# A fused transformer-and-convolution chain: gate stored by column, head sums inverted by log and exponential, image 1's attended products placed later, relus of two images on two engines

### Which function is being tuned?

```python
x = x + dwconv3x3(x, lpu_w)                       # "local": nine taps
qkv = windows(roll(x)) @ qkv_w.T                  # 8x8 windows, 16 heads of 8
bias = 16 * sigmoid((hard_swish(table @ cpb_w1.T) @ cpb_w2.T)[rel])   # table: 15x15 offsets
attn = softmax(scale * qn @ kn.T + bias + mask, axis=1)   # over the 16 HEADS
x = rs1 * x + LN(out_proj(attn @ v))              # x2
h = x2 @ pw1.T ; h = h + dwconv3x3(h, dw_w)       # 4 chunks of 128 channels
x3 = rs2 * x2 + LN((srs * relu(h)**2 + srb) @ pw2.T)
# adder block: shift conv (weights rounded to powers of two), then -sum|p - w|, three times
x4 = relu(bn3(adder3(shift3(a2))) + x3),  a2 = relu(bn2(adder2(...)))
# then two more attention-like blocks that start from x4
```

### What does the change do?

The gate (hard swish of the 15 x 15 offsets) is stored by column, so that eight table products read it in place; the expanded copy is gone (`gate[:, SIDE * x:SIDE * x + WS * SIDE]`). Of image 1's nine local taps, two move from TensorE to VectorE. The head sums are added up one by one; the reciprocal becomes exp(-ln) on ScalarE. Image 1's attended products move behind hidden(0) and the first dense taps, and TensorE's order in dense changes. Two ninths of the second fused weight are made by VectorE. Image 1's relus ahead of t3 and for x4 go to VectorE. Small products that fold constants move behind shift3, and warm-up products are fewer.

```diff
-DENSE_CUTS, HIDDEN_CUT, DEPTH_CUTS = (4, 6), 2, (3, 5)
+DENSE_CUTS, SPREAD_CUTS, DEPTH_CUTS = (4, 7), (2, 6), (3, 5)
 NORM2_CUTS, LATE_CUTS, SHIFT_CUT = (4, 7), (6, 8), 5
 AHEAD, HALVES, HALVES_FIRST, GATHER_FIRST = 4, (12, 7), (6, 4), 8
 SECOND = (0, 2, 3, 1)
-SPANS_ACT = 5
+LOCAL_FIRST = 1
+LOCAL_PE = 7
+FUSE_POOL = 7
...
-        def expand(eng, lo, hi):
-
-            base = gate[:, :]
-            return eng(spans[:, lo:hi], bass.AP(base.tensor, base.offset + lo, [list(base.ap[0]), [1, hi - lo], [1, WS], [SIDE, SIDE]]))
...
+            def fuse(m, n):
+                pool.tensor_tensor(ffw[:, m, 0:n], ffw[:, m, 0:n], pw1[:, C * m:C * m + C].unsqueeze(1).to_broadcast([C, n, C]), ALU.mult).then_inc(ffw_pool, 1)
...
+            fuse(0, TAPS)
+            pool.wait_ge(ready_act, 2)
             pool.wait_ge(sums_dve, 1)
-            centre(1)
-            fuse(1)
+            fuse(1, FUSE_POOL)
...
-            act.wait_ge(gate_dve, 1)
-            expand(act.copy, 0, SPANS_ACT).then_inc(spans_act, 1)
...
-            act.wait_ge(lpu_pe, 1)
-            act.copy(x1[:, 1, 0:PX], PB[:, 7, 0:PX]).then_inc(x1_act, 1)
-            act.copy(x1[:, 1, PX:PX + SHIFT], PB[:, 7, 0:SHIFT]).then_inc(x1_act, 1)
...
+            act.wait_ge(dw_in[1], 16)
+            act.activation(ffw[:, 1, CENTRE], ffw[:, 1, CENTRE], ACT.Identity, bias=one).then_inc(ready_act, 1)
             act.wait_ge(ffn_in, 16)
             act.activation(wo_mean[:, :], wo, ACT.Copy, scale=1.0 / C)
             act.wait_ge(depth_in, 16)
             for m in range(HC):
-                act.activation(pw2m[:, m], pw2[:, m], ACT.Copy, scale=-1.0 / C, accum_out=pw2_mean[:, m:m + 1]).then_inc(pw2_act, 1)
-            act.wait_ge(pw2_act, HC)
+                own.mark(act.activation(pw2m[:, m], pw2[:, m], ACT.Copy, scale=-1.0 / C, accum_out=pw2_mean[:, m:m + 1]))
+
+            def inverse_sums(b):
+                act.wait_ge(sums_dve, b + 1)
+                own.link(act.activation(rsum[:, b], rsum[:, b], ACT.Ln))
+                act.activation(rsum[:, b], rsum[:, b], ACT.Exp, scale=-1.0).then_inc(rsum_act, 1)
+
+            inverse_sums(0)
+            own.wait()
             for m in range(HC):
                 act.activation(pw2m[:, m], pw2[:, m], ACT.Identity, bias=pw2_mean[:, m:m + 1]).then_inc(pw2m_act, 1)
+            exps(1)
             act.wait_ge(pw2m_act, HC)
             act.activation(pw2c[:], pw2m[:], ACT.Copy, scale=col("srs"))
-            exps(1)
...
             norm1(0)
+            inverse_sums(1)
+            hidden(0)
             act.wait_ge(pv_pe, 4)
             reorder(act.copy, 1, 0).then_inc(ot_act, 1)
-            hidden(0)
             norm1(1)
...
-            for b in range(B):
-                act.wait_ge(fold2_pe, b + 1)
-                act.activation(a2[:, b], PB[0:P1, 5 + b, 0:PX], ACT.Relu, bias=bn(bn_bias, 1, 0, P1), scale=bn(bn_nscale, 1, 0, P1)).then_inc(a2_act, 1)
+            act.wait_ge(fold2_pe, 1)
+            act.activation(a2[:, 0], PB[0:P1, 5, 0:PX], ACT.Relu, bias=bn(bn_bias, 1, 0, P1), scale=bn(bn_nscale, 1, 0, P1)).then_inc(a2_act, 1)
...
-            for b in range(B):
-                act.wait_ge(sum3_dve, b + 1)
-                act.activation(x4[:, b], sum3[:, b], ACT.Relu, bias=bn(bn_bias, 2)).then_inc(x4_act, 1)
+            act.wait_ge(sum3_dve, 1)
+            act.activation(x4[:, 0], sum3[:, 0], ACT.Relu, bias=bn(bn_bias, 2)).then_inc(x4_act, 1)
...
+            def local(b, some):
+                acc = rows(x1[:, b, 0:PX])
+                for k in some:
+                    tap = shifted(xp, b, taps[k])
+                    so_far = tap if k == 0 else rows(PB[:, 7, 0:PX]) if b and k == LOCAL_PE else acc
+                    own.link(dve.scalar_tensor_tensor(acc, tap, col("lpu", taps[k]), so_far, ALU.mult, ALU.add))
+                if TAPS - 1 in some:
+                    dve.tensor_copy(x1[:, b, PX:PX + SHIFT], x1[:, b, 0:SHIFT]).then_inc(x1_dve, 1)
+
+            dve.wait_ge(pad_pool, 2)
+            local(0, range(0, LOCAL_FIRST))
             dve.wait_ge(gate_pe, 1)
-            own.link(dve.tensor_scalar(gate[:, :], PB[:, 6, 0:CPB], 3.0, 0.0, ALU.add, ALU.max))
+            by_column = gate[:, :].rearrange("p (c r) -> p c r", c=SIDE)
+            offsets = PB[:, 6, 0:CPB].rearrange("p (r c) -> p c r", c=SIDE)
+            own.link(dve.tensor_scalar(by_column, offsets, 3.0, 0.0, ALU.add, ALU.max))
             own.link(dve.tensor_scalar(gate[:, :], gate[:, :], 6.0, 1.0 / 6.0, ALU.min, ALU.mult))
-            dve.tensor_tensor(gate[:, :], gate[:, :], PB[:, 6, 0:CPB], ALU.mult).then_inc(gate_dve, 1)
-
-            dve.wait_ge(pad_pool, 2)
-            acc = rows(x1[:, 0, 0:PX])
-            for k, t in enumerate(taps):
-                tap = shifted(xp, 0, t)
-                own.link(dve.scalar_tensor_tensor(acc, tap, col("lpu", t), acc if k else tap, ALU.mult, ALU.add))
-            dve.tensor_copy(x1[:, 0, PX:PX + SHIFT], x1[:, 0, 0:SHIFT]).then_inc(x1_dve, 1)
+            dve.tensor_tensor(by_column, by_column, offsets, ALU.mult).then_inc(gate_dve, 1)
+
+            local(0, range(LOCAL_FIRST, TAPS))
+            dve.wait_ge(lpu_pe, 1)
+            dve.wait_ge(pad_act, 1)
+            local(1, range(LOCAL_PE, TAPS))
...
+            def third_inputs():
 
                 own.mark(dve.tensor_scalar(n3a[:, :], w3a, -0.5, None, ALU.mult))
-                own.link(dve.tensor_reduce(shift3_sum[:, :], raw2[0:P1, P1 + KX * P1:RAWW], AX.X, ALU.add))
+                own.mark(dve.tensor_reduce(shift3_sum[:, :], raw2[0:P1, P1 + KX * P1:RAWW], AX.X, ALU.add))
+                dve.wait_ge(fold2_pe, 2)
+                own.link(dve.tensor_scalar(a2[:, 1], PB[0:P1, 6, 0:PX], bn(bn_nscale, 1, 0, P1), bn(bn_bias, 1, 0, P1), ALU.mult, ALU.add))
+                dve.tensor_scalar(a2[:, 1], a2[:, 1], 0.0, None, ALU.max).then_inc(a2_dve, 1)
...
-            def row_sums(b, some=range(2)):
-
-                for s in some:
-                    dve.wait_ge(exp_act, RG * b + 2 * s + 2)
-                    by = prob[:, b].rearrange("k r p h i -> k r (p h i)")
-                    own.mark(dve.tensor_tensor(head_sums[:, b, s], by[:, 2 * s], by[:, 2 * s + 1], ALU.add))
+            def row_sums(b, some=range(1, RG)):
+
+                by = prob[:, b].rearrange("k r p h i -> k r (p h i)")
+                for r in some:
+                    dve.wait_ge(exp_act, RG * b + r + 1)
+                    if r > 1:
+                        own.wait()
+                    own.mark(dve.tensor_tensor(head_sums[:, b], by[:, 0] if r == 1 else head_sums[:, b], by[:, r], ALU.add))
 
             def head_total(b):
                 own.wait()
-                first = head_sums[:, b, 0]
-                by = first.rearrange("k (p h i) -> k p h i", p=2, h=HG)
-                own.link(dve.tensor_tensor(first, first, head_sums[:, b, 1], ALU.add))
+                by = head_sums[:, b].rearrange("k (p h i) -> k p h i", p=2, h=HG)
                 own.link(dve.tensor_tensor(by[:, :, 0:2], by[:, :, 0:2], by[:, :, 2:4], ALU.add))
                 dve.tensor_tensor(rsum[:, b].rearrange("k (p i) -> k p i", p=2), by[:, :, 0], by[:, :, 1], ALU.add).then_inc(sums_dve, 1)
 
-            def head_reciprocal(b):
-                dve.wait_ge(sums_dve, b + 1)
-                own.link(dve.reciprocal(rsum[:, b], rsum[:, b]))
+            def fuse_rest():
+                dve.wait_ge(ready_act, 2)
+                dve.tensor_tensor(ffw[:, 1, FUSE_POOL:TAPS], ffw[:, 1, FUSE_POOL:TAPS], pw1[:, C:2 * C].unsqueeze(1).to_broadcast([C, TAPS - FUSE_POOL, C]), ALU.mult).then_inc(ffw_dve, 1)
 
             def probabilities(b, pairs):
                 dve.wait_ge(exp_act, RG * b + RG)
+                dve.wait_ge(rsum_act, b + 1)
...
             probabilities(0, range(2))
-            row_sums(1)
+            row_sums(1, range(1, 2))
             reorder(0)
+            row_sums(1, range(2, RG))
             head_total(1)
-            head_reciprocal(1)
-            probabilities(1, range(0, 1))
             norm1_end(0)
-            probabilities(1, range(1, 2))
+            probabilities(1, range(2))
+            dve.wait_ge(ffn_in, 16)
+            fuse_rest()
             reorder(1)
...
             for _, o, i in layer_units(3, VECTOR):
                 distance(t3[:, :], w3a[:, o:o + 1], i)
+            mixer()
             summed(dve, 3)
             for b in range(B):
                 dve.scalar_tensor_tensor(sum3[:, b], PB[:, 3, PX * b:PX * b + PX], bn(bn_nscale, 2), x3[:, b], ALU.mult, ALU.add).then_inc(sum3_dve, 1)
+            dve.wait_ge(sum3_dve, B)
+            dve.tensor_scalar(x4[:, 1], sum3[:, 1], bn(bn_bias, 2), 0.0, ALU.add, ALU.max).then_inc(x4_dve, 1)
...
-            keep_warm(0, 9)
+            keep_warm(0, 7)
             pe.wait_ge(cpb_in, 16)
             mm(PB[:, 6, 0:CPB], cw1, table, start=True, stop=True).then_inc(gate_pe, 1)
-
-            pe.wait_ge(diag_dve, TAPS - len(DIAG_ACT))
+            keep_warm(0, 1)
...
```

(137 more changed lines are left out.)

24 lines of the change are left out of this document (10 added, 14 removed).

### Where does the old version spend its time?

How to read it: one execution, slowest core, us unless ns; L and a number is a source line. 1 busy time by engine, 2 the same in 40 slices (tenths; PEclk the granted TensorE clock), 3 DMA queues, 4 the chain that set the end, 5 groups by cost and what they waited for, 6 DMA issues and landing times.

```text
span 158.6 us, 3467 instructions; the slowest of 8 cores (157.8 to 158.7 us)
## 1 busy us (share of the span) xinstructions
PE 150.6 (95%) x1371; PEld 95.6 (60%) x1371; DVE 125.7 (79%) x327; ACT 97.6 (62%) x223; POOL 24.6 (15%) x49
## 2 busy tenths in 40 slices
PE   6899699899999999999999999999999999999993
PEld 2577466366797888655664544345555455658771
DVE  1995568999698999938998995799999995425782
ACT  3987368653134332648698972799999992422270
POOL 6485150740000004000000000000000003520000
PEclk9999999999999999999999999999999999999999
DMA  5921499000000000000000000000000000000001
GB/s 116 218 56 45 125 241 303 26 4 0 4 0 0 4 0 0 0 0 4 0 2 4 0 0 0 4 2 0 0 4 0 2 0 4 0 2 0 0 0 66
DMA packets 2407, 4.90 MB, mean 31 GB/s; under 512 B 469, under 2 KB 1367, under 8 KB 2391
## 3 DMA queue, kind: packets, MB, share of 16 engines
q1 hardware_dynamic: 2113, 4.42, 10.5%
q10 hardware_dynamic: 278, 0.27, 0.6%
HBM read 4.36 MB, written 0.32 MB: 30 GB/s over the span
## 4 chain that ended last, share of the span: by engine, by line
PE 77%; DVE 9%; DMA 6%; ACT 4%; issue 1%
PE PB L1301 19%; PE PB L1291 15%; PE PB L1267 10%; PE PB L1428 4%; DMA postab<-ptab 2%; DVE prob L858 2%; DMA pos_rows<-postab 2%; PE PB L1279 2%; DMA early_pack<-in_early 2%; PE PB L1333 2%; PE PB L1131 2%; PE PB L1489 2%; PE PB L1261 1%; ACT prob L541 1%; PE PB L1069 1%
## 5 line engine op out<-in xcount | busy, mean ns | idle before, releaser
L942 DVE TENSOR_SCALAR prob<-t,adder_pack 128x512 f32<-128x512 f32 (+1 forms) x86 | 33.0, 463 | 0.1
L634 ACT ACTIVATE products<-PB,n3a 128x512 f32<-128x512 f32 x52 | 30.2, 882 | 0.6 <-DVE t L995 0.6
L1301 PE MATMUL PB<-prob,adder_pack 128*32 128x512 f32 x152 | 29.8, 596 | 0.0
L1301 PE MATMUL PB<-products,adder_pack 128*32 128x512 f32 x104 | 29.8, 601 | 0.0
L1291 PE MATMUL PB<-prob,adder_pack 128*32 128x256 f32 (+1 forms) x134 | 21.8, 491 | 0.0
L942 DVE TENSOR_SCALAR prob<-t2p,adder_pack 128x512 f32<-128x512 f32 (+1 forms) x57 | 19.8, 422 | 0.8 <-PE PB L1291 0.7
L1291 PE MATMUL PB<-products,adder_pack 128*32 128x256 f32 (+1 forms) x80 | 20.0, 489 | 0.0
L634 ACT ACTIVATE products<-t2p,n2a 128x512 f32<-128x512 f32 (+1 forms) x34 | 18.4, 625 | 2.4 <-DVE t2p L985 1.4
L1267 PE MATMUL PB<-x2p,ffw 128*128 128x256 f32 x72 | 17.4, 382 | 0.0
L1301 PEld LDWEIGHTS PB<-prob,adder_pack 128*32 128x32 f32 x152 | 12.8, 108 | 5.9 <-issue 2.1
L1267 PEld LDWEIGHTS PB<-x2p,ffw 128*128 128x128 f32 x72 | 13.1, 189 | 1.7
(11 more groups left out here) (284 smaller groups left out, 263.9 us busy)
## 6 DMA issues: line engine op xcount, KB each, us to landing
ffw<-in_dw SPq DMA_DIRECT2D x2, 576.0 KB, 7.4
late_pack<-in_late SPq DMA_DIRECT2D x1, 864.0 KB, 8.2
adder_pack<-in_adder SPq DMA_DIRECT2D x1, 407.5 KB, 7.5
attn_pack<-in_attn SPq DMA_DIRECT2D x1, 386.0 KB, 5.6
ffn_pack<-in_ffn SPq DMA_DIRECT2D x1, 320.0 KB, 4.2
depth_pack<-in_depth SPq DMA_DIRECT2D x1, 274.0 KB, 6.2
x_raw<-in_x SPq DMA_DIRECT2D x2, 128.0 KB, 2.7
pos_rows<-postab SPq DMA_DIRECT2D x1, 256.0 KB, 3.5
```

Source lines behind the costliest of these rows:

```text
L634: act.activation(slot[:, 0:PX] if len(src.shape) == 2 else slot, src, ACT.Abs, bias=bias, scale=0.5).then_inc(unit_act, 1)
L942: dve.tensor_scalar(slot[:, 0:PX] if len(src.shape) == 2 and src.shape[-1] == PX else slot, src, w, None, ALU.max).then_inc(unit_dve, 1)
L1301: ins = mm(PB[P1 * j:P1 * j + P1, 3], sel32[:, P1 - 1 - u % P1:2 * P1 - 1 - u % P1], slot, start=False, stop=False, tile_position=(0, P1 * ...
```

### How fast was the old version?

| what | value |
|---|---|
| time, median of 3 runs | 160.19 us (160.11 to 160.31) |
| profiled execution: own time, span | 161.01 us, 158.7 us |
| TensorE matmul busy | 150.6 us (95%) |
| VectorE busy | 125.7 us (79%) |
| ScalarE busy | 97.6 us (62%) |
| GpSimd busy | 24.6 us (15%) |
| granted TensorE clock | 0.998 to 1.0 on all cores |
| attended product of one window pair, TensorE | 0.85 us |
| add of head sums 128x512; reciprocal 128x128, VectorE | 0.69 us; 0.94 us |

### What did the forecast say?

One chain through TensorE, the postab round trip and VectorE bounds up to the scores, then VectorE's depthwise work, then TensorE, then the adder units; +1.2 - 0.4 - 0.3 = +0.5 us on 160.19; predicted 160.6 us, range 158.7 to 161.8.

### Did it help?

Change in run time: +3.2%.

The changed kernel takes 165.41 us (165.11 to 166.21) against 160.19 us before, a ratio of 1.0325 with a 95% interval of 1.03 to 1.0349. The profiled execution took 165.31 us, its slowest core 163.5 us. VectorE is busy for 126.5 us and TensorE for 151.4 us, each within 1 us of before, so almost nothing was added as work. Where an execution of some run fell in a slower state, in which the cores of one die take longer at a lower clock, it is left out of the ratios and their intervals, but not of the medians. The cores, which lay within 0.9 us of each other before, now do not agree.

What follows compares the result with a forecast made beforehand.

Steps and rivals of the forecast that it cites:

- The likely case: Whole kernel: 160.6 us, with slower by over 0.2% given the highest chance, 0.50.
- +1.2: At shift_first(0), the product released by x3 of image 0: 1.2 us later than before, the table's gain included.
- -0.7: Behind shift_first(0): 0.4 us saved up to t3 in the adder stage, 0.3 us ahead of x4's products.
- TensorE's wait: Ahead of shift_first(0), which x3 releases: start 1.2 us later than 62.35 us; no loss of clock was mentioned.
- The delay: VectorE's depthwise taps: start near 45.4 instead of 43.94 us; 0.2 of that 1.4 us regained ahead of image 1's normed.
- absorbed: Adder stage: the small products moved behind cost no time, since the 128 units wait for their producers.
- the table: Table products: expansion copies vanish, but the eight products stand behind four local taps in TensorE's queue; 0.4 to 0.6 us saved.
- the copy's 1.24: At the table: the expansion copy's 1.24 us, which the prediction said would not be saved in full.
- The adder transition: Adder stage: one warm-up product fewer (0.3 us) and parallel relus bring t3 some 0.4 us forward.
- The products on x4: After the adder stage: the warm-up ahead of x4's products goes, saving 0.33 us.

Runs made afterwards that it cites:

- both places filled: Changed kernel with five warm-up products ahead of shift_first(0), two ahead of the fold before a2 and two instead of one behind it: 163.58 us, ratio 1.0189.

### Why the prediction had the sign right and the size wrong

The forecast was 160.6 us (its terms add up to 160.7), 0.4 above before; measured were 165.41, 5.2 above. The likely case, the range and its upper end of 161.8 were all too low.

The main cause is image 1's attended products standing behind hidden(0) and seven dense taps in TensorE's order. VectorE's order puts its part of them ahead of all depthwise taps, so VectorE waited 3.42 us and then ran late through a stretch in which it is nearly solid, up to x3 of image 0. TensorE had done all that stands ahead in its order by then, and stood idle for 2.15 us ahead of shift_first(0), the first product that reads x3. This part of the change alone (with the order of the dense taps and of VectorE's and ScalarE's steps that goes with it), put into the kernel before, gave 165.04 us against 160.36: +4.7 us. There shift_first(0) came 3.1 us later, and the slowest core had one drop of the clock. In the changed kernel with that order put back, shift_first(0) starts at 60.91 us on the earliest core, against 63.26 with the new order and both places filled, and there is no idle time ahead of it. The order acts in two ways: a plain delay, and a hole in TensorE's work behind which the granted clock falls.

On the slowest core of the profiled execution the span grew by 4.8 us (158.7 to 163.5). Of it, 2.0 us had been lost when shift_first(0) started; behind it the schedule gained 0.5 us, and two drops of the clock from 1.0 to 0.5, that is from 2.4 to 1.2 GHz, cost 3.3 us. The prediction had +1.2, -0.7 and nothing in these three places.

- **The step that failed: TensorE's wait was priced as time only.** The prediction moved shift_first(0) behind x3, which leaves TensorE idle there, and put the clock at nothing without saying so. The trace has 2.15 us of idle, then a granted clock of 0.5 and eight matmuls that took 3.56 instead of 1.89 us. Five warm-up products in the hole, with nothing made earlier, left 1.07 us of it, took the drop away on every core and brought 165.41 down to 163.36 us. The Trainium skill, "TensorE: Matmul & The Clock Gate", section "What's actually happening", says that "the default state is throttled, and activity releases the throttle"; the trace agrees in part, with 0.5 behind the hole on five of eight cores and 1.0 on all with the hole half filled, but three cores held 1.0 behind the same hole.
- **The delay, foreseen but undersized.** The prediction had hidden(0) at 38.9 us (39.12 measured) and the depthwise taps at 45.4 (45.79, 1.85 later than before instead of 1.46). It took back 0.2 us from VectorE's wait of 0.55 us ahead of image 1's normed; that wait grew to 0.71 us instead. So shift_first(0) came 2.0 us later on the slowest core and 1.5 on the earliest, of a forecast 1.2. With the clock held on every core (first hole filled, small products put back) the kernel still took 1.9 us more than before, of a forecast 0.4: the schedule alone would have passed the upper end of the range, 1.6 us above before. The order of the attended products is the source of it: with it put back, the cores at full clock had a median of 157.5 us, against 159.5 without and 158.0 in the kernel before. So it costs 2.0 us of schedule, and the rest of the change gives back 0.5.
- **A second drop, from small products moved.** The prediction said that the small folding products behind shift3 were absorbed, since the units wait for their producers. In time they are: on the core with a held clock the first units start 3.67 us after the fold's copies, against 3.87 before. But five of eight cores dropped to 0.5 at 104 to 109 us. Two warm-up products ahead of the fold and one more behind it did not cure this (163.58 us with the first hole filled too, 10 of 32 cores at a lower clock in four executions). With the small products put back ahead of the fold, one more warm-up product behind it and the first hole filled, no core dropped in any execution and the time was 162.27 us. Taken against the kernel before on each one's chip, the second drop is then worth 0.9 to 1.1 us, and both together 3.3 of the 5.2 us. That the place of the small products brings it is shown by the cores that drop, on two chips, and not by the times, whose intervals overlap; why it does stays open.
- **Steps that held, and how far.** The eight products that read the gate in place gained 0.2 us at the table, less than the forecast 0.4 to 0.6, but not the copy's 1.24, as they stood behind four taps. The adder transition gained 0.2 of a forecast 0.4 us. The products on x4 started 1.48 us after sum3 instead of 1.92, 0.44 gained of a forecast 0.33.

What is left open: why some cores drop and others, with the same hole, do not; which of the products in the adder transition is the weak one; and the drops at 32 to 44 us in the changed kernel with that order put back. There one core had 1.61 us of idle TensorE ahead of its drop, where the kernel before had 0.38; the warm-up products removed around the attention were not tried by themselves. The relus on two engines were not tried alone either; they were in the kernel that kept its clock on all cores, so they do not bring a drop by themselves.

### What carries over to other kernels?

When work of one engine is moved behind work of another, follow it to the first instruction that is stuck behind it in a third order: here two products of 0.85 us each were moved on TensorE, and VectorE's whole depthwise stage stood behind them. Price a wait of TensorE by what follows it too: behind a hole of 2.15 us the next eight matmuls took up to 3.56 instead of 1.89 us on five of eight cores, and the slowest of eight decides. Warm-up products and the place of small products are part of the schedule; fill a hole first, as a test, before looking for lost time in the work.

### What was not expected of the hardware?

The drop is not certain. With the same hole of 2.15 us in the profiled executions, the late products alone lost the clock on two of eight cores and the whole change on five of eight at that place; and a stretch in which TensorE shows as busy throughout can lose it too, at 104 us.

VectorE's three half_masks of image 1 (the rows with qbd) take 0.87 us on three cores of the changed kernel with image 1's attended products put back, and 0.99 to 2.47 on the five on which GpSimd's product for the fused weights runs on for 0.3 us or more beside them. On core 3 that product had waited for its weights from DRAM. From that kernel, core 1 and core 3, in timelines:

```profile
19.38 2.62 POOL L419 TENSOR_TENSOR ffw<-ffw,ffn_pack 128x1152 f32<-128x1152 f32 x1 [4.73 <-DVE rnorm L761]
...
22.61 0.87 DVE L785 TENSOR_SCALAR qbd<-qn,small 128x256 f32<-128x256 f32 x3
```

```profile
22.35 2.62 POOL L419 TENSOR_TENSOR ffw<-ffw,ffn_pack 128x1152 f32<-128x1152 f32 x1 [6.95 <-DMA ffn_pack<-in_ffn]
23.18 2.47 DVE L785 TENSOR_SCALAR qbd<-qn,small 128x256 f32<-128x256 f32 x3
...
30.95 1.04 PE L1195 MATMUL PB<-top,ident_b 128*128 128x512 bf16 x4 [1.49 <-DVE top L841]
```

On core 3 TensorE was then idle for 1.49 us, against 0.26 on core 1, and the clock fell to 0.5 from 33 us on. The Trainium skill, "SBUF — State Buffer", section "Who interferes with whom", says that a tensor_scalar of VectorE can enter a mode that takes the port pair it shares with GpSimd, and that the loser waits for the whole instruction; the rows agree with a wait, 1.6 us on core 3, whose three masks end 0.68 us after GpSimd's product. It is no effect of the change: cores 5 and 6 of the kernel before had 1.79 and 1.97 us there.
